# Layer 0 of a two-layer transformer: sums and signs of the ternary weights moved in time and between engines, and the transposes of the maxima ranked first in the plan

## The diff under test

The raw weights are loaded by the SP queue before the first moves of queries. VectorE sums the magnitudes of the first two weights after the split of projection 0 and of the third after that of projection 3. The scale is computed in unit 2, after its second piece of maxima. GpSimd makes the signs, with two compares and a subtraction for each weight, after its moves of keys; VectorE did it with one compare and one fused compare and subtraction. In the plan a turn of any unit but the first gets rank 0 in place of 2 among choices that could start at the same time, and the planner's cost of the last reduction of a unit is 250 ns in place of 500 ns for all units but the first.

```diff
--- before.py
+++ after.py
@@ -158,10 +158,10 @@
     bank_free, reader, taken = [0.0] * 7, [None] * 7, {}
     evacuated, neg_at, max_at, out_at, out_done = [], {}, {}, {}, {}
     next_max, next_couple, next_mix, next_project, items = [0, 0], 0, 0, 0, 0
-    half, splits, summed = 0, [], []
+    half, splits = 0, []
     turns, outs = [], []
     tail = [("pair", j) for j in range(4)]
-    scales, signs = [("scale",)], [0, 1, 2]
+    scales = [("scale",)]
     to_project, what_slot = [], {}
     last_unit = len(units) - 1
     group_last = {last: g for g, (_, _, _, last) in enumerate(groups)}
@@ -197,6 +197,10 @@
         ready, n = splits.pop(0)
         order.append(("split", n))
         dve = max(dve, ready) + 690.0
+        if n in (0, 3):
+            mine = (0, 1) if n == 0 else (2,)
+            order.extend(("sum", which) for which in mine)
+            dve += 1750.0 * len(mine)
         evacuated[n] = dve + HOP
 
     while True:
@@ -212,15 +216,8 @@
         at = slot_free[items % 2]
         now = max(pe, at)
         pending = [(max(now, neg_at[t]), 0, ("turn", t)) for t in turns] + [(max(now, out_at[o]), 1, ("out", o)) for o in outs]
-        if u > last_unit and not turns and not summed:
-            order += [("sum", n) for n in range(3)]
-            dve = max(dve, pe) + 3 * 1750.0
-            summed.append(dve + HOP)
-        if summed and scales:
-            pending.append((max(now, summed[0]), 0, scales[0]))
-        if signs and not scales and dve <= pe:
-            order.append(("signs", signs.pop(0)))
-            dve = max(dve, pe) + 3400.0
+        if scales and u == 2 and i >= 2:
+            pending.append((now, 0, scales[0]))
         if 0 in turns:
             pass
         elif u <= last_unit:
@@ -230,7 +227,7 @@
         if pending:
             pending = [(max(ready, pick(homes(entry))[0]), rank, entry) for ready, rank, entry in pending]
             start, _, entry = min(pending, key=lambda p: (p[0], p[1]))
-            choices.append((start, 2, "item", entry))
+            choices.append((start, 0 if entry[0] == "turn" and entry[1] > 0 else 2, "item", entry))
         if to_project:
             choices.append((max(pe, to_project[0][1]), 0, "pair", to_project[0][0]))
         if next_couple < len(couples) and next_project == projections:
@@ -247,7 +244,6 @@
             behind = group_of[couples[min(next_couple, len(couples) - 1)][:2]] - next_mix
             choices.append((start, 0 if behind >= 3 else 4, "mix", next_mix))
         if not choices:
-            order += [("signs", n) for n in signs]
             return order, taken
         start, _, kind, what = min(choices, key=lambda c: (c[0], c[1]))
         if next_mix == 0 and next_project == projections and start - pe > BUSY + HOP / 2:
@@ -307,7 +303,7 @@
                 dve = max(dve, pe + HOP) + 2 * per * width * DVE_COLUMN + 130.0
                 next_max = [u, i + 1]
                 if i + 1 == len(maxes[units[u][1]]):
-                    dve += 500.0
+                    dve += 500.0 if u == 0 else 250.0
                     neg_at[u] = dve + HOP
                     turns.append(u)
                     next_max = [u + 1, 0]
@@ -504,6 +500,8 @@
                     at = TILE * par + MAX_ROW
                     sp.dma_start(k3[at:at + 2, :, :].rearrange("r h (s n) -> r (h s) n", n=P).bitcast(FP32),
                                  ones[0:2, :].unsqueeze(1).broadcast_to([2, PAIRS * SEQ // P, P])).then_inc(ones_in, 16)
+                for n in range(3):
+                    sp.dma_start(raw[n][:, :], ternary[n][0].rearrange("p a b -> p (a b)")).then_inc(raw_in[n], 16)
                 for half in range(HALVES):
                     for part in range(2):
                         move(sp, 0, (half,), Q, part)
@@ -517,9 +515,6 @@
                 move_quad(1, Q)
                 for u in range(1, NU):
                     put_max(sp, u)
-                    if u == 1:
-                        for n in range(3):
-                            sp.dma_start(raw[n][:, :], ternary[n][0].rearrange("p a b -> p (a b)")).then_inc(raw_in[n], 16)
                     if u < 5:
                         move_quad(2 + (u - 1) // 2, (Q, K)[(u - 1) % 2])
 
@@ -539,6 +534,14 @@
                     move(pool, 0, (1,), K, part, moved_to=pool_moved[0])
                 for part in range(2):
                     move(pool, 1, (0, 1), K, part, moved_to=pool_moved[1])
+                pool.wait_ge(scaled, 3)
+                for n, (_, signs) in enumerate(ternary):
+
+                    nc.gpsimd.tensor_scalar(signs, raw[n][:, :], half_scale[:, n:n + 1], None, ALU.is_gt).then_inc(sign_steps, 1)
+                    nc.gpsimd.tensor_scalar(raw[n][:, :], raw[n][:, :], minus_half[:, n:n + 1], None, ALU.is_lt)\
+                        .then_inc(sign_steps, 1)
+                    pool.wait_ge(sign_steps, 2 * n + 2)
+                    nc.gpsimd.tensor_tensor(signs, signs, raw[n][:, :], ALU.subtract).then_inc(signs_done, 1)
 
             @block.vector
             def _(dve):
@@ -612,15 +615,6 @@
                     if j < 2:
                         for t in range(2 * j, 2 * j + 2):
                             measure_rows(nc, dve, next_rows, t)
-
-                def take_signs(n):
-
-                    signs = ternary[n][1]
-                    dve.wait_ge(scaled, 3)
-                    nc.vector.tensor_scalar(signs, raw[n][:, :], minus_half[:, n:n + 1], None, ALU.is_lt).then_inc(sign_steps, 1)
-                    dve.wait_ge(sign_steps, n + 1)
-                    nc.vector.scalar_tensor_tensor(signs, raw[n][:, :], half_scale[:, n:n + 1], signs.bitcast(FP32), ALU.is_gt, ALU.subtract)\
-                        .then_inc(signs_done, 1)
 
                 nc.vector.memset(ones[:, :], 1.0).then_inc(ones_set, 1)
                 nc.vector.memset(small[:, :], 1.0).then_inc(warm, 1)
@@ -636,8 +630,6 @@
                         split(*rest)
                     elif kind == "sum":
                         sum_magnitudes(*rest)
-                    elif kind == "signs":
-                        take_signs(*rest)
                     elif kind == "item":
                         n = number[tuple(rest)]
                         dve.wait_ge(filled, n + 1)
```

## The computation

```python
# layer 0, attention (x: 2 x 1024 x 256, 16 heads of 16)
q = (x @ wq.T).reshape(b, s, H, HD).transpose(0, 2, 1, 3)    # k and v alike
scores = jnp.einsum('bhqd,bhkd->bhqk', q, k) / np.sqrt(HD)
scores = jnp.where(causal, scores, -jnp.inf)
prob = jax.nn.softmax(scores, axis=-1)
out = jnp.einsum('bhqk,bhkd->bhqd', prob, v)
out = out.transpose(0, 2, 1, 3).reshape(b, s, d)
return out @ wo.T

# layer 0, feed-forward: its three weights are made ternary
def ternary_quant(w):
    s = jnp.mean(jnp.abs(w))
    q = jnp.clip(jnp.round(w / s), -1.0, 1.0) * s
    return w + jax.lax.stop_gradient(q - w)
w1q, w3q, w2q = ternary_quant(w1), ternary_quant(w3), ternary_quant(w2)
g = jax.nn.silu(x @ w1q.T) * (x @ w3q.T)
return g @ w2q.T

# the whole
x = x + L0_attn(layernorm(x))
x = x + L0_ffn(layernorm(x))
x = x + L1_attn(layernorm(x))   # 32 heads of 64 in 8 groups, rope, alibi, tanh cap
x = x + L1_ffn(layernorm(x))    # 8 experts of rank 64, soft gate
```

## Where the time went without the edit

| | |
|---|---|
| median of 3 runs | 415.1 us (411.74 to 441.71) |
| the profiled execution's own time | 408.21 us |
| its span, slowest core | 406.4 us (403.2 to 406.4 over the cores) |
| granted TensorE clock, by core | 0.952 to 0.962 |
| TensorE busy | 370.1 us, 91% |
| VectorE busy | 297.4 us, 73% |
| ScalarE busy | 217.5 us, 54% |
| GpSimd busy | 105.8 us, 26% |

### Its profile

How to read it: one execution, slowest core, us unless ns; L and a number is a source line. 1 busy time by engine, 2 the same in 40 slices (tenths; PEclk the granted TensorE clock), 3 DMA queues, 4 the chain that set the end, 5 groups by cost and what they waited for, 6 DMA issues and landing times. The chain is left out here.

```text
span 406.4 us, 7125 instructions; the slowest of 8 cores (403.2 to 406.4 us)
## 1 busy us (share of the span) xinstructions
PE 370.1 (91%) x2634; PEld 233.4 (57%) x2634; DVE 297.4 (73%) x495; ACT 217.5 (54%) x369; POOL 105.8 (26%) x127
## 2 busy tenths in 40 slices
PE   8999979999999996978999797699899999999986
PEld 8763643354454452436787675555557466565585
DVE  2528996678878866475757689259999999997763
ACT  1322525566767775562655565186456565587421
POOL 0056000000000000000565013057355464586300
PEclk9999985799999997798999999699999999999999
DMA  7335409604300000000960084614353843730010
GB/s 145 104 102 132 80 3 255 124 15 80 65 19 3 4 2 2 2 0 2 284 237 0 0 178 111 166 40 119 80 144 87 241 101 89 179 83 26 27 52 26
DMA packets 21741, 34.62 MB, mean 85 GB/s; under 512 B 5128, under 2 KB 12296, under 8 KB 21580
## 3 DMA queue, kind: packets, MB, share of 16 engines
q1 hardware_dynamic: 20524, 32.59, 31.9%
q0 software_dynamic: 768, 1.18, 1.3%
q10 hardware_dynamic: 416, 0.40, 0.4%
HBM read 14.96 MB, written 0.72 MB: 39 GB/s over the span
## 5 line engine op out<-in xcount | busy, mean ns | idle before, releaser
L674 ACT ACTIVATE a_probs<-psum 128x512 f32<-128x512 f32 (+2 forms) x160 | 79.3, 557 | 50.5 <-PE psum L735 28.2
L557 DVE TENSOR_REDUCE a_part_max<-psum 128x2 f32<-128x1024 f32 (+2 forms) x80 | 86.1, 1114 | 15.1 <-PE psum L743 10.2
L1364 ACT ACTIVATE arena<-psum 128x896 f32<-128x896 f32 (+4 forms) x48 | 38.9, 810 | 47.7 <-PE psum L1633 47.1
L1330 POOL TENSOR_TENSOR arena<-arena,keep_sb 128x128 f32<-128x128 f32 x64 | 50.3, 804 | 30.3 <-ACT arena L1386 30.3
L1454 DVE TENSOR_TENSOR arena<-arena 128x896 f32<-128x896 f32 (+6 forms) x52 | 48.5, 933 | 3.5 <-PE psum L1654 1.2
L735 PE MATMUL psum<-a_q,a_k 50*128 50x512 f32 (+3 forms) x192 | 42.1, 452 | 5.4 <-DMA a_q<-a_max_low 2.4
L836 PE MATMUL psum<-a_probs,a_values 128*17 128x512 f32 (+3 forms) x384 | 43.3, 526 | 1.0 <-ACT a_out_sb L686 1.0
L735 PEld LDWEIGHTS psum<-a_q,a_k 50*128 50x128 f32 x192 | 20.0, 195 | 40.1 <-ACT a_probs L674 34.6
L1632 PE MATMUL psum<-queries,keys_hh 128*128 128x512 f32 (+4 forms) x96 | 36.9, 390 | 6.7 <-DMA queries<-a_q_low 5.9
L2006 POOL CAST keys_hh<-arena 112x1024 fp32r<-112x1024 f32 x1 | 1.0, 1041 | 159.8 <-DMA arena<-key_aux 159.8
L1654 PE MATMUL psum<-arena,a_values 128*64 128x512 f32 (+7 forms) x256 | 41.1, 424 | 1.1 <-POOL arena L1330 1.0
(11 more groups left out here) (192 smaller groups left out, 657.4 us busy)
## 6 DMA issues: line engine op xcount, KB each, us to landing
keys_hh<-a_k_high SPq DMA_DIRECT2D x26, 128.0 KB, 2.3
queries<-a_q_high SPq DMA_DIRECT2D x26, 128.0 KB, 2.4
a_raw<-w SPq DMA_DIRECT2D x3, 768.0 KB, 7.9
arena<-wq SPq DMA_DIRECT2D x1, 2048.0 KB, 12.6
a_wo<-wo SPq DMA_DIRECT2D x8, 256.0 KB, 2.8
queries<-a_q_low SPq DMA_DIRECT2D x13, 128.0 KB, 2.3
keys_la<-a_k_low SPq DMA_DIRECT2D x12, 128.0 KB, 2.4
rows<-x SPq DMA_DIRECT2D x4, 256.0 KB, 7.8
```

The source lines that it names most:

```text
L557: nc.vector.reduce_max(part_max[:, u % 2, s, :, pair:pair + per, qb], scores, AXIS.X).then_inc(free, 1)
L674: nc.scalar.activation(to[:, pair:pair + per, par, :], score_bank(c, par, per * (512 - q0)).rearrange("k (b n) -> k b n", b=per), ACT.Exp, ...
L1330: nc.gpsimd.tensor_tensor(part, part, keep[:, :].unsqueeze(1).broadcast_to([P, REP, OB]), ALU.mult).then_inc(masks_done, 1)
L1364: nc.scalar.activation(to, scores, ACT.Tanh, scale=1.0 / (30.0 * HD1 ** 0.5)).then_inc(tanhs_done, 1)
```

## Expected

VectorE was taken to bound the attention's first part, to about 64 us, with TensorE and ScalarE taking turns in the second half. Gains of 6.2 us less 1 us for loads gave 409.5 us, range 401 to 417 us.

## Timing with the edit

The edit saved 1.4% of the run time.

The changed kernel takes 403.45 us, median of 4 runs (402.80 to 403.83); the kernel before took 413.42 us beside it. The ratio is 0.9855, 95% interval 0.9806 to 0.9904. On a later occasion the same two kernels gave 0.9807 (0.9733 to 0.9881). So the change is faster by about 1.5 to 2% (by the two intervals 1.0 to 2.7%), inside the forecast range and on the forecast side. In some executions the cores of one die ran at a lower clock and took longer (the kernel before once 440.18 us, with cores 4 to 7 at 0.80 to 0.82); such executions are in the medians and not in the ratios.

A forecast was written before the change was run, and what follows sets the result against it.

The forecast's parts named there:

- the gain in the tail: End of the attention: earlier transpose 3.7 us, clock 1.8 us and last signs 0.7 us saved, 6.2 us in sum.
- the loss at the start: Start of the attention: raw weight loads meet the first quad's moves, and 1 us is taken back.
- The earlier transpose: Last unit: transpose near 148.3 instead of 152.15 us, so scores start near 153.3 instead of 157.02 us; about 3.7 us saved.
- The clock: 156 to 168 us, granted clock 0.57: 2.4 GHz would save some 3 to 4 us; half, 1.8 us, was counted.
- The sums hold up only the first output pair: Tail: the 5.07 us of sums on VectorE at 153.20 us hold up the first output pair only; no saving counted.
- Two sums fit into VectorE's idle time ahead of the first maxima: Start: two sums of 1.74 us each fit into VectorE's 7.84 us of idle time before 25.04 us.
- The last signs: Tail: the last signs end at 182.19 us, just when the last reciprocal starts; without them about 0.7 us is saved.
- The early loads: Start: three raw weight loads meet the first quad's moves, DMA already 0.49 busy from 20 to 40 us; 1 us lost.
- The prediction's account of how the change could lose: Start: loads delay query moves, VectorE stands in sums, first maxima 6 to 8 us later; about 418 us, or 423.
- GpSimd's signs have slack of over 100 us: GpSimd, from about 60 us on: the signs moved there have over 100 us of slack.

## Review

### Why the prediction was right, and which terms were off

The forecast was 409.5 us, a little over 5 us less than before; the ratio measured is 0.9855, which is 6.0 us of 413.4. The direction and the main mechanism were right. That the net came so near is in part luck: both the gain in the tail (8.8 us by median against 6.2) and the loss at the start on the slowest core (about 5 us against 1) were larger than forecast, and the two errors offset each other.

**Main cause.** The time was won in the tail of layer 0's attention, which shrank from 42.6 to 33.8 us by the median of the cores: the last unit's maxima are transposed 0.3 instead of 4.2 us after they are ready, and with that TensorE's idle gap ahead of the last unit's scores (2.3 to 2.4 us on every core) and the low clock behind it are gone (granted clock from 156 to 168 us 0.57 to 0.78 before, 1.00 after). Maxima to last exponential fell by 6.9 us, last exponential to feed-forward by 2.0 us. With the transposes ranked first in the plan and nothing else changed, maxima to transpose and transpose to last exponential were by median as short as with the whole change (0.5 and 22.9 us against 0.3 and 23.0; before 4.2 and 25.9), and the ratio was 0.9907. But the last stage then grew from 12.5 to 16.7 us, since the last signs still stood on VectorE ahead of the last reciprocal and TensorE idled 3.02 us for it, so the tail was only 2.5 us shorter. It takes both parts: the earlier transpose, and the sums and signs out of the tail, so that the end of it does not wait for them.

**The earlier transpose, forecast at 3.7 us: right.** The transpose stood 3.9 us nearer to its maxima, and so did the scores behind it (5.2 instead of 9.1 us after the maxima on the slowest core). The reason given, the rank, is sufficient but not the only one: with the rank put back and only loads, sums, scale and signs moved, the transpose came 1.0 us after the maxima. The prediction did not see that the sums and the scale also held the transpose back in the plan's books.

**The clock, forecast at 1.8 us, half of what the rows offered: too small.** Transpose to last exponential went from 25.9 to 23.0 us by median and from 27.0 to 23.0 us between the slowest cores, though six more pieces of the plan stand in it. No other gap brought the fall back into that stretch: the granted clock is 1.00 there on all eight cores. Clock and transpose together gave 6.9 us against the 5.5 forecast; what the clock gave apart from the order of the pieces was not measured by itself. The Trainium skill, "TensorE: Matmul & The Clock Gate", Part 1, says that this clock is throttled by default and that activity releases it; the trace agrees, in that the low clock of 0.57 stands right behind 2.37 us of idle TensorE and is gone with it.

**The sums hold up only the first output pair: right up to the last exponential, wrong behind it.** With the transposes ranked first and nothing moved, 5.07 us of sums ran on VectorE at 149.97 us, and by median neither of the two stages ahead of the last exponential was longer than without them. The last stage was: TensorE idled 3.02 us for the last reciprocal, which stood behind the last signs, and the stage took 16.7 us. With loads, sums and scale moved ahead too and the signs still on VectorE, the last signs started 24.6 instead of 28.3 us after the last maxima and the stage took 12.1 us. So the early sums, with the scale and loads that move with them, were worth 4.6 us there, a term that the sum of the prediction put at nothing.

**Two sums fit into VectorE's idle time ahead of the first maxima: right.** The next split of queries and keys into a high and a low part stands behind them on VectorE. It started at 25.7 to 27.2 us over the cores, before the change at 25.0 to 26.8 us.

**The last signs, forecast at 0.7 us: too small.** Last exponential to feed-forward went from 12.5 to 10.5 us. The prediction counted the wait alone, and had that about right: with the signs back on VectorE in the changed kernel, TensorE idled 1.56 instead of 0.90 us ahead of the last transposes on every core, and on the two cores where the clock stayed full the stage took 11.1 instead of 10.5 us. What it left out is the clock behind the wait: on the slowest core the next three groups of matmuls took 8.74 instead of 5.77 us. Over all cores the signs on VectorE made that stage 12.1 instead of 10.5 us; in the kernel's whole time (ratios 0.981 and 0.9807) it does not show.

**The early loads, forecast at a loss of 1 us: too small on the cores that set the time.** By the median of the cores the loss was 1.0 us (unit 0's maxima, the first ones, ended at 38.1 instead of 37.1 us), but on three cores it was 4 to 5 us, and the slowest core counts. Unit 0's maxima ended at 36.1 to 37.9 us before and at 36.5 to 42.6 us after, and the cores that were late there were those that ended last (400.8 and 401.9 us against 394.2 to 397.8 us). With the loads alone moved, no sums early, the kernel was about 1% slower, ratio 1.0108 (1.0006 to 1.021), with unit 0's maxima ending at up to 43.2 us; with the loads put back late, every core was through by 37.8 us. The prediction's account of how the change could lose had the query moves behind the loads in one queue right, but blamed VectorE standing in the sums. The traces show copies of queries and keys that land late, those of keys that ScalarE issues too. First the kernel before, core 3, from 8 to 40 us, then the changed one (us from issue to landing, by median, at the end of the line):

```profile
a_q<-a_kh SPq DMA_DIRECT2D x16, 32.0 KB, 2.0
...
a_k<-a_kh ACTq DMA_DIRECT2D x8, 32.0 KB, 1.9
...
a_k<-a_kl ACTq DMA_DIRECT2D x4, 32.0 KB, 1.9
```
```profile
a_raw<-w SPq DMA_DIRECT2D x3, 768.0 KB, 10.4
a_q<-a_kh SPq DMA_DIRECT2D x16, 32.0 KB, 5.1
...
a_k<-a_kh ACTq DMA_DIRECT2D x8, 32.0 KB, 7.3
...
a_k<-a_kl ACTq DMA_DIRECT2D x4, 32.0 KB, 5.7
```

The loads are issued by SyncE (SPq) and still slow ScalarE's moves (ACTq) from 1.9 to 7.3 and 5.7 us. The last move of keys that the first scores need is issued by ScalarE at 25.14 us in both kernels. It lands at 27.15 us before the change, for scores at 29.30, and at 31.50 us after it, just ahead of the scores at 31.63. The last queries that they need land at 26.75 and at 29.75 us. Issued as early as before, the moves were late only on their way, so VectorE has no part in it. The Trainium skill, "DMA: Bandwidth & Descriptors", section "Issuing engines are not separate DMA queues", says that copies started by any engine run on the same 16 DMA engines and interleave; the trace agrees. What one late move costs on this core is more than its wait, by the same pattern as in the tail. Core 3 before and after, 28 to 40 us:

```profile
28.00:32.00 4.00, 3.67 (x36) 2.12 (x35) 2.04 (x3) 0.60 (x1) 4.00 (x9) 1.00 0.47 119
32.00:40.00 8.00, 8.00 (x35) 3.33 (x34) 6.99 (x11) 2.39 (x4) 6.31 (x14) 1.00 0.64 163
```
```profile
28.00:32.00 4.00, 0.67 (x10) 0.40 (x9) 1.58 (x1) 0.08 (x1) 4.00 (x9) 1.00 0.52 122
32.00:40.00 8.00, 7.95 (x45) 3.76 (x42) 4.83 (x7) 0.60 (x1) 3.78 (x9) 0.57 0.45 103
```

3.33 us of waiting, and then 8 us at a granted clock of 0.57 in which VectorE got 4.83 us of work instead of 6.99.

**GpSimd's signs have slack of over 100 us: right in substance.** They ran from 67.4 to 103.0 us on core 3, which leaves 84 us to the feed-forward, and VectorE's maxima kept their length (median 1216 ns before and after).

**Left open.** Between 60 and 86 us every version has a stretch at the low clock, and its length differs from core to core (mean granted clock of that window 0.70 to 0.83 before, 0.67 to 0.82 after). With the transposes' rank put back and all else moved, the kernel came out at a ratio of 0.9949 (0.9897 to 1.0001) although its tail was only 1.1 us longer than the change's; on cores 0 to 3 of its trace unit 0's maxima ended 1.4 us later than with the change and the middle units took as long, by median, and the rest of the difference stays without a cause. With the loads late and the sums among the maxima of later units, three cores stayed low beyond 100 us, and the time varied from 404.2 to 414.7 us. TensorE was shown busy for 29.27 of 30 us there at a clock of 0.56, which goes against a plain reading of the rule above that activity releases the clock. What decides the length of these stretches was not isolated.

### What to carry to other kernels

When a wait ahead of TensorE goes, look at the granted clock of the next 10 us, on each core: here removed or added waits of 0.7 to 3.3 us carried some 3 us or more of slower matmuls on some cores and none on others, and a sum that leaves this out can be too small on both sides. A bulk load moved to an idle-looking start must be weighed against the small copies that it meets on whatever engine's queue, and read core by core, since the slowest core sets the time. Two parts of a change that free the same step (here the rank and the moved sums both freed the last transpose) do not add up in that step. The second can still be needed elsewhere: with the transpose early, the late signs became the wait of the last stage. Each alone is worth running.

### What was not expected of the hardware

The same early loads delayed four cores by 3 to 5 us against the kernel before and the others by about 1 us at most, in the same execution: unit 0's maxima ended between 36.5 and 42.6 us, and on the other occasion between 36.7 and 42.7 us on other cores. The late cores are those whose loads came late: the third load landed at 26.0 to 27.8 us on the four cores that ended these maxima at 39.0 us or later, and at 22.9 to 24.3 us on the other four (36.5 to 37.3 us). On those four the first load was also issued later, at 9.4 to 10.4 instead of 8.0 to 8.4 us; what sets that is open. On the other occasion the four cores with the third load at 26.2 to 27.2 us ended at 38.9 to 42.7 us, the other four at 36.7 to 39.3 us. On GpSimd a compare of 128x1536 values with a scalar took 4.16 us and the subtraction 3.46 us; VectorE's compare took 1.01 us and its fused compare and subtraction 1.82 us. So the signs of one weight take 11.8 us there against 2.83 us.
